# Per-group signals for block scaling, a chained row maximum, and another order of the VectorE's fourth slot

### Which function is being tuned?

```python
gate = silu(bitlinear(x_gated, w_gate)); up = bitlinear(x_gated, w_up)
x = x + bitlinear(gate * up, w_down)             # act_quant needs max|h| of each row of h = gate * up
normalized = (weight + lora_delta).reshape(O, I // 128, 128) / exp(scale_log)
w_eff = cb[searchsorted(thresholds, normalized)] * exp(scale_log) + lora_delta
x = x + x @ w_eff.T @ W_base.T + b_base + routed_experts(x @ w_eff.T)
```

### What was edited?

Each of ACT's four scalings of a block row now signals by itself, and the DVE waits for them one by one instead of for the fourth. The maxima of the first two chunks of h are written into two columns behind the row of h, and the maximum of the third chunk is taken over its columns and those two, so the small reduction over three maxima is gone. In the DVE's fourth slot (b == 3), `x_max` of batches 5 to 7 is taken apart: batches 5 and 6 are done at the end of slot 2, batch 7 after `y_safe(2)`; the residual of batch 0 comes first, and `ms_l` follows it, ahead of the second chunk.

```diff
-                    ins = act.activation(cond[:, k, c], cond[:, k, c], ACT.Copy, scale=scl_inv[:, k, g:g + 1])
-                ins.then_inc(condn_done, 1)
+                    act.activation(cond[:, k, c], cond[:, k, c], ACT.Copy,
+                                   scale=scl_inv[:, k, g:g + 1]).then_inc(condn_done, 1)
...
-                dve.wait_ge(condn_done, k + 1)
...
                 for g in range(KH):
+                    dve.wait_ge(condn_done, KH * k + g + 1)
...
-                link(dve.tensor_reduce(hmax[:, b % 2, c:c + 1], hs, AX.X, ALU.max, apply_absolute_value=True))
+                if c < NC - 1:
+                    row_max, src = hrow[b % 2][:, F + c:F + c + 1], hs
+                else:
+                    row_max, src = hred[:, b:b + 1], hrow[b % 2][:, f0:F + NC - 1]
+                link(dve.tensor_reduce(row_max, src, AX.X, ALU.max, apply_absolute_value=True))
...
-                link(dve.tensor_reduce(hred[:, o], hmax[:, b % 2, :], AX.X, ALU.max))
...
                 if b == 3:
-                    x_max(5, NB)
                     residual(0)
+                    dve.wait_ge(msh_done, 1)
+                    dve.tensor_tensor(ms_l, bank_ms..., ms_h.bitcast(F32), ALU.subtract).then_inc(msl_done, 1)
                 if b < NB:
                     hidden_chunk(b, 1)
...
                 if b == 3:
-                    dve.wait_ge(msh_done, 1)
-                    dve.tensor_tensor(ms_l, bank_ms..., ms_h.bitcast(F32), ALU.subtract).then_inc(msl_done, 1)
                     y_safe(2)
+                    x_max(7, NB)
...
                     y_mean(2)
+                    x_max(5, 6)
+                    x_max(6, 7)
```

More of the change, by code:

```diff
@@ L224, in build @@
         silu = wbt_flat[:, 0:2 * CHUNKS[0][1]].rearrange("p (i f) -> p i f", i=2)
-        hbuf = [raw[0][:, i * F:(i + 1) * F] for i in range(2)]
-        patterns = raw[0][:, 2 * F:4 * F].bitcast(I16)
+        hrow = [raw[0][:, i * (F + NC - 1):(i + 1) * (F + NC - 1)] for i in range(2)]
+        hbuf = [row[:, 0:F] for row in hrow]
+        patterns = raw[0][:, 2 * F + 8:4 * F].bitcast(I16)
         h_i = patterns[:, 0:2 * KF * P].rearrange("p (i f) -> p i f", i=2)
-        h_bits = raw[0][:, 2 * F:4 * F].bitcast(BF16)[:, 0:2 * KF * P].rearrange("p (i f) -> p i f", i=2)
+        h_bits = raw[0][:, 2 * F + 8:4 * F].bitcast(BF16)[:, 0:2 * KF * P].rearrange("p (i f) -> p i f", i=2)
         ht_i = patterns[:, 2 * KF * P:3 * KF * P].rearrange("p (j e) -> p j e", j=KF)
         xt_i = patterns[:, 3 * KF * P:3 * KF * P + 2 * H].rearrange("p (i k e) -> p i k e", i=2, k=KH)
-        hmax = sb("hmax", [P, 2, NC])
         hred = sb("hred", [P, NB])
@@ L1358, in _ @@
                 if b == 3:
-                    x_max(5, NB)
                     residual(0)
+                    dve.wait_ge(msh_done, 1)
+                    dve.tensor_tensor(ms_l, bank_ms.rearrange("p (k c) -> p k c", k=KH),
+                                      ms_h.bitcast(F32), ALU.subtract).then_inc(msl_done, 1)
                 if b < NB:
@@ L1370, in _ @@
                 if b == 3:
-                    dve.wait_ge(msh_done, 1)
-                    dve.tensor_tensor(ms_l, bank_ms.rearrange("p (k c) -> p k c", k=KH),
-                                      ms_h.bitcast(F32), ALU.subtract).then_inc(msl_done, 1)
                     y_safe(2)
+                    x_max(7, NB)
                 if b == 1:
```

### What does the profiler show before the change?

How to read it: one execution, slowest core, us unless ns; L and a number is a source line. 1 busy time by engine, 2 the same in 40 slices (tenths; PEclk the granted TensorE clock), 3 DMA queues, 4 the chain that set the end, 5 groups by cost and what they waited for, 6 DMA issues and landing times.

```text
span 152.1 us, 2134 instructions
## 1 busy us (share of the span) xinstructions
PE 138.4 (91%) x661; PEld 84.7 (56%) x661; DVE 114.1 (75%) x302; ACT 96.1 (63%) x156; POOL 11.0 (7%) x31
## 2 busy tenths in 40 slices
PE   6779999998799967898579999999999999999993
PEld 2256665753356544446234545454576766797792
DVE  2799999989999999999978856998996031035561
ACT  3799998996997975965365659797663403400200
POOL 7000000000000033200004200000000000000000
PEclk9999999999999999999968999999999999999999
DMA  5999999849600430603100905150400000000193
GB/s 172 336 402 421 419 414 404 323 130 396 225 0 0 86 45 5 129 0 69 26 0 0 166 2 107 22 97 2 95 0 4 0 0 0 4 0 0 63 377 112
DMA packets 19486, 19.22 MB, mean 126 GB/s; under 512 B 13474, under 2 KB 13858, under 8 KB 19476
## 3 DMA queue, kind: packets, MB, share of 16 engines
q1 hardware_dynamic: 19476, 19.10, 39.8%
HBM read 13.82 MB, written 2.10 MB: 105 GB/s over the span
## 4 chain that ended last, share of the span: by engine, by line
PE 50%; DVE 27%; ACT 10%; issue 8%; DMA 2%; SPq 0%; ACTq 0%; DVEq 0%
PE bank L971 15%; PE bank L918 12%; ACT tern_d L526 6%; PE bank L881 6%; PE bank L887 6%; DVE hmax L1322 5%; DVE raw_gate L1319 4%; PE bank L929 3%; DVE junk L1158 2%; DMA cond<-in_cond_w 2%; DVE rmax L1208 2%; ACT cond L492 2%; PE bank L978 1%; DVE tern_i L1203 1%; PE bank L863 1%
## 5 line engine op out<-in xcount | busy, mean ns | idle before, releaser
L881 PE MATMUL bank<-tern_g,head_sb 128*128 128x464 bf16 (+1 forms) x96 | 22.6, 357 | 1.0 <-DVE tern_u L1204 0.8
L887 PE MATMUL bank<-tern_u,head_sb 128*128 128x464 bf16 (+1 forms) x96 | 22.5, 357 | 0.6 <-DVE raw_gate L1319 0.6
L918 PE MATMUL bank<-tern_d,delta 128*128 128x512 bf16 (+1 forms) x88 | 22.0, 399 | 0.5 <-DVE tern_d L1204 0.5
L971 PE MATMUL bank<-m_h,fr 128*128 128x512 f32 (+1 forms) x72 | 22.3, 378 | 0.0
L1319 DVE TENSOR_TENSOR raw_gate<-bank,wbt 128x464 f32<-128x464 f32 (+1 forms) x24 | 15.1, 631 | 4.2 <-ACT wbt L624 3.7
L624 ACT ACTIVATE wbt<-bank,s_g 128x464 f32<-128x464 f32 (+1 forms) x24 | 14.9, 633 | 3.4 <-PE bank L881 3.3
L1322 DVE TENSOR_REDUCE hmax<-raw_gate 128x1 f32<-128x464 f32 (+1 forms) x24 | 15.1, 631 | 0.8
L631 ACT ACTIVATE raw_gate<-raw_gate,hq 128x1376 int16<-128x1376 f32 x8 | 11.5, 1438 | 6.5 <-DVE hq L1329 6.5
L918 PEld LDWEIGHTS bank<-tern_d,delta 128*128 128x128 bf16 (+1 forms) x88 | 9.0, 103 | 11.5 <-issue 1.9
L887 PEld LDWEIGHTS bank<-tern_u,head_sb 128*128 128x128 bf16 x96 | 9.3, 98 | 10.0 <-DVE raw_gate L1319 1.2
L796 PE MATMUL bank<-wbt,cond 128*128 128x512 f32 x32 | 14.8, 599 | 0.0
(11 more groups left out here) (177 smaller groups left out, 226.8 us busy)
## 6 DMA issues: line engine op xcount, KB each, us to landing
raw_gate<-in_w_gate_t SPq DMA_DIRECT2D x4, 688.0 KB, 7.4
raw_up<-in_w_up_t SPq DMA_DIRECT2D x4, 688.0 KB, 12.3
xs<-in_x SPq DMA_DIRECT2D x8, 256.0 KB, 13.2
out_x<-xs SPq DMA_DIRECT2D x7, 256.0 KB, 2.2
raw_down<-in_w_down_t SPq DMA_DIRECT2D x2, 768.0 KB, 5.4
cond<-in_cond_w SPq DMA_DIRECT2D x4, 256.0 KB, 4.6
wbt<-in_w_base_t SPq DMA_DIRECT2D x4, 256.0 KB, 9.2
raw_down<-in_w_down_t SPq DMA_DIRECT2D x2, 512.0 KB, 7.6
```

The lines of the kernel that those rows point to most:

```text
L881: mm = pe.matmul(bank_g[n % 2][:, 0:w], xq_t[:, b % 2, k, :], tern_g[:, k, f0:f0 + w], start=(k == 0), stop=(k == KH - 1))
L887: mm = pe.matmul(bank_u[n % 2][:, 0:w], xq_t[:, b % 2, k, :], tern_u[:, k, f0:f0 + w], start=(k == 0), stop=(k == KH - 1))
L918: mm = pe.matmul(bank_down[:], h_t[0:rows, b % 2, j, :], tern_d[0:rows, j, :], start=(j == 0), stop=(j == KF - 1))
L971: pe.matmul(bank_y[n_res][:, h0:h1], a[:, b, k, :], m[:, k, h0:h1], start=(n == 0), stop=False)
```

### How fast was the old version?

| | before |
|---|---|
| time, median of 3 runs (us) | 153.8 |
| profiled execution: time, span (us) | 153.92, 152.1 |
| PE busy | 138.4 us, 91% |
| DVE busy | 114.1 us, 75% |
| ACT busy | 96.1 us, 63% |
| granted clock of PE, mean | 0.989 |

### What was predicted before the run?

The DVE paces 42 to 77 us, then PE, full to the end, bounded by two waits on the DVE's fourth slot. -1.75 - 1.3 - 0.6 + 1.2 = -2.45 us; with the clock kept about 2.7 us, so 151.3 us, range 150.2 to 152.9.

### Did it help?

The edit saved 1.3% of the run time.

The changed kernel takes 151.8 us (median of 4 runs, 151.67 to 152.05) against 153.79 us before in the same comparison: ratio 0.9872, 95% interval 0.9842 to 0.9902, so about 2.0 us less. The profiled execution took 151.75 us, its span is 149.9 us and the granted clock of PE is 1.00 throughout.

The account below looks back on a forecast made before the run.

Parts of the forecast that it names:

- What the clock was worth: Behind the first wait, x1_transposes(0), PE ran at granted clock 0.66 over 5 us, costing about 1.7 us.
- The start of the first transposes: x1_transposes(0), waiting on ms_l until 77.02 us, would start about 2.45 us earlier, at about 74.6 us.
- that of the second: x1_transposes(1), at 84.84 us before, would wait for x1_low(0) and residual(1), which end only near 82.1 us.
- the clock was kept: Behind the shorter first wait: end moves about 2.7 us with the clock kept, 2.45 us with it lost as before.
- the second wait: At x1_transposes(1): PE asks at 80.7 us, but the DVE's residual(1) ends only near 82.1 us.
- the two maxima put ahead: Two x_max of one batch put ahead of ms_l add about 0.6 us each, 1.2 us in the sum.
- the vector engine's list ahead of them: Slots 0 to 2 lose three small reductions, about 0.19 us each with gaps, 0.6 us in the sum.
- The PE list behind it has no other wait of size.: Behind x1_transposes(1) PE meets no further sizeable wait; the end moves by about 2.7 us with the clock kept.
- batch 5 as a danger: Slower case: clock drops behind the new wait (1.7 us), batch 5 over 1 us late to its gate product: about 154.3 us.
- the two waits on the fourth slot: What counts is how early PE passes x1_transposes(0), 2.62 us idle until 77.02 us, and x1_transposes(1), at 84.84 us.
- The forecast that nothing of them would show at the end: Per-group signals give up to 0.85 us to the first normalise, expected to be swallowed later.
- The reason given: ACT later stands 0.39 us for a weight load at 25.10 us, expected to swallow the first normalise's gain.

### Why was the prediction right in its time, and where its sum was not?

**The main cause.** The kernel became 2.0 us faster (153.79 to 151.8 us) because two things that ended within 0.13 us of each other before both came earlier. The tensor engine came 2.83 us earlier to the transposes just ahead of a gate product of batch 5: its 2.62 us wait shrank to 0.83 us, and it no longer ran at its lower clock behind it. But that product needs a silu, at the end of a chain that starts at `x_scales`, the vector engine's last work before the quantisation of batch 5, and leads through the quantisation, two DMA transposes and ACT. This chain came only some 2.0 us earlier, and the tensor engine now stands 0.57 us for it. Of the 2.0 us, 1.31 are from `x_scales` (80.19 instead of 81.50 us), and 0.68 from the transposes of the hidden rows of batch 3, which were taken up 4.57 instead of 5.25 us after their issue. With the product 2.09 us of lead are left, and they are kept to the end.

**What was luck.** The 0.68 us were not aimed at. The landing is slow where a fetch of code falls into the transposes: 4.6 to 5.5 us in eight profiled executions, against 3.7 us in the four in which 11 added matmuls (of zeros, results unused) had moved the fetch away. The change moved the tensor engine, and with it the place of the fetch within the transposes. The same 11 matmuls in the changed kernel took the 0.57 us wait away, and it took 151.37 us.

**Where the 1.31 us come from.** Four small reductions fell away, 0.16 us and a gap each, about 4 x 0.19 = 0.76 us. The maximum of batch 7's input fills most of a gap in which the vector engine used to wait for a silu (0.80 us before, 0.25 after), but three maxima in place of one cost 1.40 + 0.68 - 1.75 = 0.33 us more: 0.22 us net. The chained maxima alone brought `x_scales` 0.82 us forward and took 0.6 us off the time; the new order of the slot alone 0.38 and 0.8 us. Without the per-group signals the changed kernel has `x_scales` at 80.40 us; the 0.21 us to 80.19 are within what profiled executions differ by.

**What the clock was worth.** The prediction took 1.7 us for it, from a granted clock of 0.66 over 5 us. That time is in the trace, but it did not all reach the end. Executions of the kernel before with the clock kept took 153.34 us and those with it lost 153.97 us: 0.6 us. The rest was covered by the chain of transposes: in the profiled execution with the per-group signals alone, the clock stayed up behind the 2.62 us wait, and the tensor engine then stood 0.79 us at the product of batch 5. With the fetch moved out of the transposes, by 11 matmuls elsewhere, the same loss cost 1.3 us (152.64 us in three executions against 153.91 us in nine). The new order alone kept the clock in 8 of 12 executions, where the kernel before kept it in 6 of 28; with the clock kept in both it took 152.99 against 153.34 us, so that 0.35 of its 0.8 us are not the clock's.

**Right.** The start of the first transposes was given as 74.6 us and was 74.52; that of the second as near 82.1 us, and was 81.80; the clock was kept; and the second wait, 1.14 us, took part of the gain back as forecast. In the first of these two errors cancelled: the two maxima put ahead took 1.40 us and not 1.2, and the vector engine's list ahead of them came 0.76 us forward and not 0.6. In the second the list came forward by 1.30 us (81.69 to 80.39 us), where the prediction had allowed 0.95.

**The step that failed.** "The PE list behind it has no other wait of size." It had one: 0.57 us, for the silu of batch 5. It took 0.74 us of the 2.83 us by which PE came earlier to the transposes just ahead of it (the wait, and the overlap with the product before), so that 2.09 us remained, where the prediction had counted on 2.7. The prediction named batch 5 as a danger, but through its own input; it was the hidden rows of batch 3, queued behind that input, that came late. The time lay in the range because the sum was too large by little: 151.3 us forecast, 151.8 measured.

**The frame of the sum was wrong too.** It took the two waits on the fourth slot for all that the end depends on. With all of `x_max` moved into the fourth slot the first wait is gone altogether and the first transposes start 0.84 us earlier still, but the second and third waits are longer (1.68 and 0.71 us), and the product of batch 5 comes only 0.19 us earlier: `x_scales` came 0.32 us earlier and the landing took 0.13 us more. That kernel took 151.61 us against 152.36 us of the changed kernel beside it. In these traces the order inside the list shortened a wait on one engine; the chain behind the whole list followed the sum of the list and the gaps in it.

**Per-group signals.** The forecast that nothing of them would show at the end holds: alone 153.86 us against 153.91, and the changed kernel without them 152.11 us against 152.36. The reason given was not borne out. The first normalise gained 0.29 us and not 0.85, as the engine's own list then ended the wait, and the wait of 0.39 us at 25.10 us did not swallow it but moved to 24.90 us. Where it goes after that these runs do not settle.

**What stays open.** The changed kernel took 151.8 us in one comparison and 152.36 us in another, with ratios 0.9872 and 0.9898 whose intervals overlap; differences below half a microsecond between kernels of different comparisons are not shown by the times alone. Why a fetch of 1.3 us stops the transposes only about 1 us after its start is not shown either.

### What carries over to other kernels?

Where a shorter wait lets an engine come sooner to a later point, follow every chain that also ends at that point, through DMA queues and the lists of other engines, before the whole gain is booked; here the wait that grew next had been 0.13 us of slack in the trace before. A vector list without gaps is shortened by removing work and by filling its waits, while its order only decides which engine stands where. And a lost clock is worth what it adds to the path, which executions sorted by their granted clock show, and not the sum over its stretch.

### What did the runs show of the hardware that was not expected?

- A fetch of code into a running kernel held up a transfer. One packet of 0.02 MB of an instruction queue, 0.9 to 1.4 us long, started between issue and landing of the hidden transposes, and about 1 us after its start they almost stood still for about 1 us (in the changed kernel 1 to 10 GB/s, then up to 293). In eight profiled executions with the fetch there, the queue's order unchanged, the rows were taken up 4.6 to 5.5 us after their issue; in four, with 11 matmuls more ahead of it on PE, the fetch came elsewhere and it took 3.7 us. Moving it made the changed kernel 0.4 us faster (151.37 against 151.8 us; on one chip 1.0 us, against 152.36). There were 5 packets in each of two instruction queues during the run.
- The clock falls in some executions and not in others of the same kernel, and not only behind the longest wait. In the kernel with the new order alone it fell to 0.58 over 62 to 66 us, behind waits of 1.3, 0.9 and 0.6 us, and the mean was 0.998 or more in 8 of its 12 executions; the kernel before had the same three waits and kept the clock there. With per-group signals alone it stayed up behind the 2.62 us wait and fell at 54 to 58 us (0.64). Where they lay fully in a fall, one-microsecond stretches showed 0.50, outside it 1.00. The Trainium skill ("TensorE: Matmul & The Clock Gate", Part 1: The HAM clock gate) gives two states for this clock gate, 1.2 and 2.4 GHz; the trace agrees.
